# Expert groups run index by index, and the rows of the first eight tiles are gathered, added and normed among the last seven groups

## The chip, the cores and the metric

The kernel runs on one core of a Trainium2 chip. A core has five engines that work side by side and meet through semaphores: PE (TensorE, matmuls; its weight loads are PEld), DVE (VectorE), ACT (ScalarE), POOL (GpSimd) and SP (SyncE, which here only issues DMAs). Each engine runs its own instructions in the order in which they are written. The metric is the device time of one execution in microseconds; the median of several runs counts.

## What is computed

Input are 8192 rows (128 sequences of 64) of 128 numbers, and as many context rows. Four blocks follow each other: an attention on the context with 16 heads, an expert layer, a second attention on the context, and a feed-forward network with rounded weights and activations.

```python
x = x + tanh(g_xattn[0]) * attention0(layernorm(x), ctx)
x = x + tanh(g_ffn[0])   * experts(layernorm(x))
x = x + tanh(g_xattn[1]) * attention1(layernorm(x), ctx, mask)
x = x + tanh(g_ffn[1])   * ffn1(layernorm(x))
```

The expert layer sends every row to 2 of 8 experts:

```python
topw, topi = top_k(softmax(ln(x) @ router_w.T + router_b), 2)
topw = topw / sum(topw)
expert(e) = gelu(ln_e(x) @ w1[e].T + b1[e]) @ w2[e].T + b2[e]
out = sum over the two chosen experts e of topw[e] * expert(e)
```

## The kernel before, in words

A tile is 128 rows; there are NT = 64. X holds all of them in SBUF. Three functions follow each other, each a block with a barrier at its end.

**layer0** (first stage) runs attention 0 and the router, tile by tile in a loop over k. A row's two places among its experts' rows are counted as the tiles come, so that each expert's rows lie in the order of the tiles: expert e owns 8192 row places in the DRAM tensors xs (inputs) and ys (outputs), and slot holds the two places of every row. POOL scatters the rows to xs. At the stage's end DVE makes a table: owner[t] is the expert and row_group[t] the place of group t, a group being 2 tiles (256 rows) of one expert. There are NGR = 71 groups, the most that can be needed. Before, they run through all groups of expert 0, then of expert 1, and so on; left over ones are unused places.

**expert_groups** works the 71 groups in a software pipeline (helper pipelined: in step s each engine runs its stages for group s less the stage's lag; the first 16 steps and the last 7 to 9 are written out, between them is a loop). In step s PE runs turn(s), hidden(s-1), project(s-2); DVE runs take_x(s) (line 936), take_y(s-2) (line 942), and prepare, which is weight preparation in the first steps; ACT runs gelu; SP loads weights and rows of a group eight groups ahead; POOL runs store, which waits for take_y of its group (semaphore y_ready) and writes yg to ys (line 999). PE's turn(t) waits for take_x(t-1), since both use one PSUM buffer, psX. In the end POOL waits until all stores have landed (y_out), then comes the barrier.

**attention_ffn** (last stage) runs attention 1 and ffn1 in a loop over k. collect(t) on DVE (lines 1486, 1489, 1492) adds the two weighted expert rows of a tile to X and takes its statistics; it waits for fetch(t) on POOL (line 1758), two indirect DMAs (gathers) from ys. norm1 is a chain of 17 small operations that turns the statistics of a chunk of tiles (NORMS) into mean and rstd; layernorm(k) follows (line 1590). Then for tile k-1: PE's turn_x (line 1153), projections of K, Q and V, scores, DVE's add_bias (line 1596) and tops, POOL's shift, ACT's exps; and one step later DVE's sums, POOL's normalise. Tiles 0 and 1 are collected and normed ahead of the loop. In the loop two tiles are collected in a step until step 10, then one. fetch stands one step ahead of collect, behind normalise up to step 5 and ahead of it from step 6 on; each waits for a free place among the YR = 8 of yr. The ffn1 work of the first tiles sets in between steps 7 and 17.

## Time and profile before

| | |
|---|---|
| median of 3 runs | 1629.56 us (1624.83 to 1634.63) |
| profiled execution | 1629.41 us, its span 1627.7 us |
| mean granted TensorE clock | 0.964 |
| PE busy | 1479.9 us, 91% of the span |
| DVE busy | 1189.1 us, 73% |
| ACT busy | 989.3 us, 61% |
| POOL busy | 705.3 us, 43% |
| layer0 | 0 to about 444 us |
| expert_groups | about 444 to 733.5 us |
| attention_ffn | 733.5 to 1627.7 us |

Times in the trace count from the start of the span. "Idle before" is how long an engine had done nothing before an instruction, with the instruction or DMA that released it. A granted clock of 1.00 is 2.4 GHz, 0.50 is 1.2 GHz.

### The profile page before, as it was taken

What the parts mean: (1) busy time and instruction counts of PE and PEld (TensorE: products, weight loads), DVE (VectorE), ACT (ScalarE), POOL (GpSimd) and SP (SyncE); (2) the same over time, 40 slices, a digit from 0 to 9 for tenths busy, and PEclk for the clock granted to TensorE, in tenths of its full rate; (3) what the DMA queues carried; (4) which work ended last, traced back from release to release, by engine and by line L of the source; (5) the groups of instructions that cost most, each with busy time, mean ns of one, the idle gap of its engine ahead of it and who ended that gap; (6) DMA issues with size and microseconds to landing.
All of it is one profiled execution on the core that took longest, in us unless ns stands there. A gap on an engine that the chain in (4) does not pass through costs nothing.

```text
span 1627.7 us, 51864 instructions
## 1 busy us (share of the span) xinstructions
PE 1479.9 (91%) x20221; PEld 1222.4 (75%) x20221; DVE 1189.1 (73%) x3134; ACT 989.3 (61%) x1990; POOL 705.3 (43%) x605
## 2 busy tenths in 40 slices
PE   5999999999389999975899999999999999999988
PEld 2777777777279999974677777787877778878764
DVE  5788888898542222216799989989899899888875
ACT  3878787875134444432556666676766666667756
POOL 2335666676601111116675554454554544333410
PEclk9999999998589999997999999999999999999999
DMA  9999960001187777721110000000000000000000
GB/s 289 390 388 381 373 235 26 25 30 34 48 271 224 226 228 229 230 85 42 28 33 18 18 20 22 22 22 22 24 23 22 25 22 19 12 12 12 14 8 24
DMA packets 95626, 169.90 MB, mean 104 GB/s; under 512 B 11984, under 2 KB 43728, under 8 KB 95152
## 3 DMA queue, kind: packets, MB, share of 16 engines
q1 hardware_dynamic: 82800, 140.35, 26.4%
q0 software_dynamic: 11600, 26.10, 5.1%
q8 instruction: 155, 2.54, 0.7%
q10 hardware_dynamic: 1008, 0.40, 0.1%
q14 instruction: 63, 0.52, 0.1%
HBM read 75.71 MB, written 91.10 MB: 102 GB/s over the span
## 4 chain that ended last, share of the span: by engine, by line
DVE 19%; PE 15%; issue 10%; ACT 9%; POOL 2%; DMA 1%; ACTq 0%; DVEq 0%; POOLq 0%
PE L1psM L1218 5%; PE L1psS L1187 3%; DVE L1den L1607 3%; PE L1psY L1161 2%; DVE L1sc L1596 2%; DVE L1x L1486 2%; ACT L1KT L1349 1%; ACT L1OT L1375 1%; ACT L1sc L1365 1%; DVE L1hc L1637 1%; ACT L1hc L1396 1%; DVE L1hc L1646 1%; ACT L1qT L1420 1%; POOL L1yr L1758 1%; PE L1psF L1266 1%
## 5 line engine op out<-in xcount | busy, mean ns | idle before, releaser
L1349 ACT ACTIVATE L1KT<-L1psY 128x512 f32<-128x512 f32 x128 | 78.1, 610 | 252.0 <-PE L1psY L1161 251.3
L926 ACT ACTIVATE GhT<-GpsH,Gwx 128x256 f32<-128x256 f32 x284 | 118.8, 471 | 155.9 <-PE GpsH L894 154.6
L1743 POOL TENSOR_TENSOR L1sc<-L1sc,L1top 128x1024 f32<-128x1024 f32 x64 | 121.9, 1905 | 208.3 <-DVE L1top L1603 208.3
L1748 POOL TENSOR_TENSOR L1sc<-L1sc,L1rden 128x1024 f32<-128x1024 f32 x64 | 123.5, 1929 | 180.7 <-DVE L1rden L1612 180.6
L792 POOL TENSOR_TENSOR L0sc<-L0sc,L0top 128x1024 f32<-128x1024 f32 x64 | 121.6, 1901 | 153.5 <-DVE L0top L550 153.4
L942 DVE TENSOR_TENSOR Gyg<-GpsY,Gwx 128x256 f32<-128x256 f32 x71 | 30.1, 424 | 194.6 <-PE GpsY L902 194.6
L1161 PE MATMUL L1psY<-L1cx,L1WK 128*128 128x128 f32 x1024 | 137.2, 278 | 12.1 <-DMA L1cx<-in_ctxT 12.1
L999 POOL DMA_DIRECT2D rows_out<-Gyg x71 | 38.5, 542 | 246.7 <-issue 246.7
L1169 PE MATMUL L1psY<-L1xnT,L1WQ 128*128 128x128 f32 x1024 | 142.6, 283 | 0.0
L1758 POOL DMA_INDIRECT L1yr<-rows_out,slot x128 | 123.1, 962 | 39.4 <-issue 24.4
L902 PEld LDWEIGHTS GpsY<-Gwx,GhT 128*128 128x128 f32 x1136 | 137.5, 192 | 3.4
L798 POOL DMA_INDIRECT rows_in<-L0xr,slot x128 | 124.7, 974 | 34.5 <-issue 31.0
L902 PE MATMUL GpsY<-Gwx,GhT 128*128 128x128 f32 x1136 | 138.2, 275 | 0.0
L1176 PE MATMUL L1psY<-L1WV,L1cx 128*64 128x512 f32 x512 | 127.0, 614 | 10.1 <-ACT L1QT L1354 9.9
L894 PE MATMUL GpsH<-GxT,Gwx 128*128 128x256 f32 x568 | 135.5, 382 | 0.0
L1161 PEld LDWEIGHTS L1psY<-L1cx,L1WK 128*128 128x128 f32 x1024 | 126.1, 194 | 12.4 <-issue 12.2
L1169 PEld LDWEIGHTS L1psY<-L1xnT,L1WQ 128*128 128x128 f32 x1024 | 126.4, 193 | 6.2 <-ACT L1xnT L1344 0.4
L1218 PE MATMUL L1psM<-L1WO,L1OT 128*128 128x128 f32 x1024 | 130.8, 281 | 0.0
L1218 PEld LDWEIGHTS L1psM<-L1WO,L1OT 128*128 128x128 f32 x1024 | 120.3, 193 | 3.3
L894 PEld LDWEIGHTS GpsH<-GxT,Gwx 128*128 128x128 f32 x568 | 103.3, 192 | 11.3
L1596 DVE TENSOR_TENSOR L1sc<-L1psS,L1bias 128x1024 f32<-128x1024 f32 x64 | 78.3, 1223 | 32.7 <-PE L1psS L1187 32.6
L318 PE MATMUL L0psS<-L0KT,L0QT 32*64 32x256 f32 x1024 | 87.4, 410 | 14.6 <-ACT L0V L448 7.3
(266 smaller groups left out, 3660.7 us busy)
## 6 DMA issues: line engine op xcount, KB each, us to landing
Gwx<-in_experts SPq DMA_DIRECT2D x71, 579.0 KB, 4.1
rows_in<-L0zero SPq DMA_DIRECT2D x1, 33792.0 KB, 93.8
rows_out<-L0zero SPq DMA_DIRECT2D x1, 33792.0 KB, 191.0
Gxg<-rows_in SPq DMA_DIRECT2D x71, 128.0 KB, 3.6
...
```

Of the source, the lines that this page charges most:

```text
L792: nc.gpsimd.tensor_tensor(sc[:, t % 4, :, :], sc[:, t % 4, :, :], top[:, t % 2, :].unsqueeze(2).broadcast_to([P, H, S]), ALU.subtract).the ...
L798: nc.gpsimd.indirect_dma_start(xs, bass.IndirectOffsetOnAxis(ap=slot[:, t, k:k + 1].bitcast(U32), axis=0), xr[:, t % XR, :], None).then_in ...
L894: last = mm(psH[:, u, m, :], wx[:, w, m * P:(m + 1) * P], xT[:, u, :], start=True, stop=True)
L902: last = mm(psY[:, u, i, :], hT[:, u, m, i * P:(i + 1) * P], wx[:, w, o2 + m * D:o2 + (m + 1) * D], start=(m == 0), stop=(m == FM - 1))
L926: nc.scalar.activation(hT[:, u, m, :], psH[:, u, m, :], ACT.Gelu, bias=wx[:, w, ob1 + m:ob1 + m + 1]).then_inc(s["h_ready"], 1)
L1161: last = mm(psY[:, c, i * P:(i + 1) * P], WK[:, j * P:(j + 1) * P], cx[:, t % CR, :], start=True, stop=True)
L1169: last = mm(psY[:, c, i * P:(i + 1) * P], WQ[:, j * P:(j + 1) * P], xnT[:, t % 2, :], start=True, stop=True)
L1176: last = mm(psY[64 * p:64 * p + 64, b, :], cx[:, t % CR, 64 * b:64 * b + 64], rhs, start=True, stop=True)
L1218: last = mm(psM[:, 1, :], OT[:, t % 2, i, :], WO[:, i, :], start=(i == 0), stop=(i == HP - 1))
L1743: nc.gpsimd.tensor_tensor(sc[:, t % SR, :, :], sc[:, t % SR, :, :], broad(top[:, t % 2, :]), ALU.subtract).then_inc(s["shifted"], 1)
L1748: nc.gpsimd.tensor_tensor(sc[:, t % SR, :, :], sc[:, t % SR, :, :], broad(rden[:, t % 2, :]), ALU.mult).then_inc(s["probs_ready"], 1)
L1758: nc.gpsimd.indirect_dma_start(yr[:, t % YR, k, :], None, ys, bass.IndirectOffsetOnAxis(ap=slot[:, t, k:k + 1].bitcast(U32), axis=0)).then ...
```

## The change

1. **Order of the groups.** The table now runs through the first group of all experts, then the second of all, and so on. It is found in another way: partition p of SBUF stands for one pair of expert and index, counts how many groups come ahead of it, and a one-hot row and four matmuls spread the result (spread, spread_ps). What doesn't depend on the counts is prepared in set_table, in step k = 8 of layer0. Rows of the first eight tiles lie in the first places of each expert, so they are written by early groups.
2. **First eight tiles.** EARLY = 8. In steps of groups 64 to 70 POOL runs fetch behind store: tiles 0 and 1 with group 64, then one tile for each group. DVE runs collect behind take_y of the same group. After the last one DVE runs the 17 norm operations on the eight tiles at once.
3. **End of expert_groups.** POOL's wait for the landed stores moves to the start of its part of attention_ffn.
4. **attention_ffn** starts at layernorm(0). Collects of tiles 8 and up begin in step 1, two in each of the steps 1 to 6 and one from step 7 on; NORMS is (0, 8), (8, 16), (16, 24) and so on, where it was (0, 2), (2, 4), (4, 6), (6, 8), (8, 12), (12, 16) and then by eights.

The core of the diff:

```diff
+EARLY = 8
...
+            pe.wait_ge(s["spread"], 2)
+            for j in range(2):
+                dst = psR[:, 128 * j:128 * j + NGR]
+                for h in range(2):
+                    last = mm(dst, values4[:, 2 * j + h, :], onehot[:, h, :], start=(h == 0), stop=(h == 1))
+            last.then_inc(s["spread_ps"], 1)
...
+            def set_table():
+
+                link(vec.tensor_reduce(pair[:, 0:1], before[:], AX.X, ALU.add))
+                link(vec.tensor_scalar(pair[:, 0:1], pair[:, 0:1], -1.0, P - 1.0, ALU.mult, ALU.add))
+                vec.tensor_scalar(pair[:, 1:2], pair[:, 0:1], float(P), None, ALU.add)
+                for c in range(3):
+                    ins = vec.tensor_scalar(thirds[:, c:c + 1], pair[:, 0:1], float(EG * (c + 1)), None, ALU.is_ge)
+                link(ins)
+                link(vec.tensor_reduce(expert[:, 0:1], thirds[:], AX.X, ALU.add))
+                vec.scalar_tensor_tensor(index[:], expert[:, 0:1], -float(EG), pair[:, 0:1], ALU.mult, ALU.add)
+                link(vec.tensor_scalar(expert[:, 1:2], expert[:, 0:1], float(P // EG), None, ALU.add))
+                for h in range(2):
+                    vec.tensor_scalar(coef[:, h, :], group_no[:, 0:E], expert[:, h:h + 1], None, ALU.is_lt)
+                    vec.tensor_scalar(same[:, h, :], group_no[:, 0:E], expert[:, h:h + 1], -1000.0, ALU.is_equal, ALU.mult)
+                    vec.tensor_copy(values4[:, h, :], pair[:, h:h + 1].broadcast_to([P, P]))
+                    ins = vec.tensor_copy(values4[:, 2 + h, :], expert[:, h:h + 1].broadcast_to([P, P]))
+                link(ins)
+                link(vec.tensor_tensor(coef[:], coef[:], same[:], ALU.add))
...
+                if k == LO:
+                    set_table()
...
-            link(vec.tensor_tensor_scan(ends[:], ones[:, 0:E], groups[:], 0.0, ALU.mult, ALU.add))
-            numbers = group_no[:].unsqueeze(2).broadcast_to([P, NGR, E])
-            link(vec.tensor_tensor(past[:], ends[:].unsqueeze(1).broadcast_to([P, NGR, E]), numbers, ALU.is_le))
-            link(vec.tensor_reduce(ownerf[:], past[:], AX.X, ALU.add))
-            vec.tensor_scalar(owner[:], ownerf[:], float(E - 1), None, ALU.min).then_inc(s["table_step"], 1)
+            vec.tensor_scalar(more[:], groups[:], index[:, 0:1], None, ALU.is_gt)
+            link(vec.tensor_scalar(until[:], groups[:], index[:, 0:1], None, ALU.min))
+            vec.tensor_tensor(chosen8[:], coef[:], more[:].unsqueeze(1).broadcast_to([P, 2, E]), ALU.mult)
+            link(vec.tensor_reduce(ahead[:], until[:], AX.X, ALU.add))
+            link(vec.tensor_reduce(place[:], chosen8[:], AX.X, ALU.add))
+            link(vec.tensor_scalar(place[:], place[:], ahead[:, 0:1], 1000.0, ALU.add, ALU.add))
+            for h in range(2):
+                vec.tensor_scalar(onehot[:, h, :], group_no[:], place[:, h:h + 1], None, ALU.is_equal).then_inc(s["spread"], 1)
+            link(vec.tensor_reduce(total[:], groups[:], AX.X, ALU.add))
+            link(vec.tensor_scalar(extra[:], group_no[:], total[:, 0:1], float(E * EG), ALU.subtract, ALU.add))
+            link(vec.scalar_tensor_tensor(extra[:], extra[:], float(E * EG), extra[:], ALU.is_ge, ALU.mult))
+            dve.wait_ge(s["spread_ps"], 1)
+            vec.tensor_scalar(owner[:], psR[:, 128:128 + NGR], 0.0, None, ALU.add).then_inc(s["table_step"], 1)
             steps3[0] += 1
-            link(vec.tensor_tensor(past[:], past[:], groups[:].unsqueeze(1).broadcast_to([P, NGR, E]), ALU.mult))
-            link(vec.tensor_reduce(startf[:], past[:], AX.X, ALU.add))
-            link(vec.scalar_tensor_tensor(startf[:], startf[:], -1.0, group_no[:], ALU.mult, ALU.add))
-            link(vec.scalar_tensor_tensor(row_group[:], ownerf[:], float(XROWS // (GE * P)), startf[:], ALU.mult, ALU.add))
+            link(vec.tensor_tensor(row_group[:], psR[:, 0:NGR], extra[:], ALU.add))
...
+
+            def collect(t, u, z4, w):
+
+                for i in early_tiles(t):
+                    dve.wait_ge(early_in[i], 32)
+                    link(vec.scalar_tensor_tensor(x1[:, i % 2, :], yr[:, i, 0, :], weight[:, i, 0:1], X[:, i, :], ALU.mult, ALU.add))
+                    link(vec.scalar_tensor_tensor(X[:, i, :], yr[:, i, 1, :], weight[:, i, 1:2], x1[:, i % 2, :], ALU.mult, ALU.add))
+                    link(vec.bn_stats(stats1[:, i, :], X[:, i, :]))
+            pipelined(dve, NGR, [(0, take_x), (2, take_y), (2, collect), (1, prepare)], turns=8, first=16)
...
+            for _ in range(3):
+                link(vec.scalar_tensor_tensor(b, y, -0.5, y, ALU.mult, ALU.mult))
+                link(vec.scalar_tensor_tensor(b, b, 1.0, v, ALU.mult, ALU.mult))
+                link(vec.scalar_tensor_tensor(y, b, 1.5, y, ALU.add, ALU.mult))
...
+            def fetch(t, u, z4, w):
+
+                for i in early_tiles(t):
+                    if i == 0:
+                        for v in range(2):
+                            pool.wait_ge(y_out[v], 16 * (LAST_GROUPS // 2 - 4))
+                    for k in range(2):
+                        nc.gpsimd.indirect_dma_start(yr[:, i, k, :], None, ys,
+                                                     bass.IndirectOffsetOnAxis(ap=slot[:, i, k:k + 1].bitcast(U32), axis=0)
+                                                     ).then_inc(early_in[i], 16)
+            pipelined(pool, NGR, [(0, store), (0, fetch)], turns=8)
...
-        NORMS = [(0, 2), (2, 4), (4, 6), (6, 8), (8, 12), (12, 16)] + [(i, i + 8) for i in range(16, NT, 8)]
-        FIRST_FETCHES = 4
+        rows_in = early["in"]
+
+
+        NORMS = [(0, EARLY)] + [(i, i + 8) for i in range(EARLY, NT, 8)]
         collects = {}
-        for t in range(2, NT):
-            k = 0 if t < 4 else max(1 + (t - 4) // 2, t - 13)
-            collects.setdefault(k, []).append(t)
-        fetches = {}
-        for k, ts in collects.items():
-            fetches.setdefault(k - 1, []).extend(t for t in ts if t >= FIRST_FETCHES)
+        for t in range(EARLY, NT):
+            collects.setdefault(max(1 + (t - EARLY) // 2, t - 13), []).append(t)
+        fetches = {k - 1: ts for k, ts in collects.items()}
...
-            for t in range(2):
-                collect(t)
-            for i in range(NORM_OPS):
-                norm1(0, i)
...
-                wait(pool, s["x_mid"], t - YR + 1)
+                wait(pool, s["x_mid"], t - YR + 1 - EARLY)
...
-            for t in range(FIRST_FETCHES):
-                fetch(t)
+            for u in range(2):
+                pool.wait_ge(early["out"][u], 16 * ((NGR + 1 - u) // 2))
```

The places that move. DVE in the last written-out steps of expert_groups, before (take_x and take_y in turn, then take_y alone; Gy_out0 and Gy_out1 count the landed stores):

```order
L936 TENSOR_SCALAR GxT<-GpsX,Gwx 128x256 [waits Gh_ps,Gw_in5,Gx_ps]
L942 TENSOR_TENSOR Gyg<-GpsY,Gwx 128x256 [waits Gy_out1,Gy_ps]
L936 TENSOR_SCALAR GxT<-GpsX,Gwx 128x256 [waits Gh_ps,Gw_in6,Gx_ps]
L942 TENSOR_TENSOR Gyg<-GpsY,Gwx 128x256 [waits Gy_out0,Gy_ps]
L942 TENSOR_TENSOR Gyg<-GpsY,Gwx 128x256 [waits Gy_out1,Gy_ps]
L942 TENSOR_TENSOR Gyg<-GpsY,Gwx 128x256 [waits Gy_out0,Gy_ps]
L834 UNCONDITIONAL_BRANCH
```

and in the change, from take_x(66) on:

```order
L989 TENSOR_SCALAR GxT<-GpsX,Gwx 128x256 [waits Gh_ps,Gw_in2,Gx_ps]
L995 TENSOR_TENSOR yg<-GpsY,Gwx 128x256 [waits y_out0,Gy_ps]
L1049 SCALAR_TENSOR_TENSOR x1<-yr,weight,X 128x128 [waits early_in0]
L1050 SCALAR_TENSOR_TENSOR X<-yr,weight,x1 128x128 [waits Gprep_step]
L1051 BN_STATS stats1<-X 128x6 [waits Gprep_step]
L1049 SCALAR_TENSOR_TENSOR x1<-yr,weight,X 128x128 [waits early_in1,Gprep_step]
L1050 SCALAR_TENSOR_TENSOR X<-yr,weight,x1 128x128 [waits Gprep_step]
L1051 BN_STATS stats1<-X 128x6 [waits Gprep_step]
L989 TENSOR_SCALAR GxT<-GpsX,Gwx 128x256 [waits Gw_in3,Gh_ps,Gx_ps,Gprep_step]
L995 TENSOR_TENSOR yg<-GpsY,Gwx 128x256 [waits y_out1,Gy_ps]
L1049 SCALAR_TENSOR_TENSOR x1<-yr,weight,X 128x128 [waits early_in2]
```

Between take_y(64) and take_x(67) now stand the adds and statistics of two tiles, each waiting for its gathers; with each later group one tile.

POOL at the end of expert_groups, before:

```order
L998 TENSOR_LOAD row_group [waits Gy_ready]
L998 ISA x2
L999 ISA
L999 DMA rows_out<-Gyg 128x256
L834 UNCONDITIONAL_BRANCH [waits Gy_out1,Gy_out0]
L1736 UNCONDITIONAL_BRANCH [waits barrier_Pool_Activation_PE_DVE_SP_gather]
L1758 DMA L1yr<-rows_out,slot 128x128 x12
```

and in the change, at group 64:

```order
L1073 TENSOR_LOAD row_group [waits Gy_ready]
L1073 ISA x2
L1074 ISA
L1074 DMA rows_out<-yg 128x256
L1084 DMA yr<-rows_out,slot 128x128 [waits y_out1,y_out0]
L1084 DMA yr<-rows_out,slot 128x128 x3
L1073 TENSOR_LOAD row_group [waits Gy_ready]
L1073 ISA x2
L1074 ISA
L1074 DMA rows_out<-yg 128x256
L1084 DMA yr<-rows_out,slot 128x128 x2
```

The gathers of tiles 0 and 1 (four), then two for each tile, stand behind the store of a group and so behind its wait for Gy_ready; the wait for y_out0 and y_out1 has left the block's end and stands ahead of the first gather, with a count of stores that ended long ago.

DVE at the start of attention_ffn, before:

```order
L1676 MEMSET L1nround 128x1
L1677 MEMSET L1nround 128x1
L1678 TENSOR_SCALAR L1identb<-ident 128x128
L1679 TENSOR_SCALAR L1identh<-ident 128x128
L1486 SCALAR_TENSOR_TENSOR L1x1<-L1yr,weight,X 128x128 [waits L1rows_in0]
L1489 SCALAR_TENSOR_TENSOR X<-L1yr,weight,L1x1 128x128 [waits L1x_one]
L1492 BN_STATS L1stats1<-X 128x6 [waits L1x_mid]
L1486 SCALAR_TENSOR_TENSOR L1x1<-L1yr,weight,X 128x128 [waits L1rows_in1]
L1489 SCALAR_TENSOR_TENSOR X<-L1yr,weight,L1x1 128x128 [waits L1x_one]
L1492 BN_STATS L1stats1<-X 128x6 [waits L1x_mid]
L1497 SCALAR_TENSOR_TENSOR L1mean1<-L1stats1 128x2 [waits L1x_mid_stats]
L1499 SCALAR_TENSOR_TENSOR L1nv1<-L1stats1 128x2 [waits L1norm1_step]
```

and in the change:

```order
L1753 MEMSET L1nround 128x1
L1754 MEMSET L1nround 128x1
L1755 TENSOR_SCALAR L1identb<-ident 128x128
L1756 TENSOR_SCALAR L1identh<-ident 128x128
L1667 TENSOR_SCALAR L1xn<-X,mean1,rstd1 128x128
L1565 SCALAR_TENSOR_TENSOR x1<-yr,weight,X 128x128 [waits early_in0]
L1568 SCALAR_TENSOR_TENSOR X<-yr,weight,x1 128x128 [waits L1x_one]
L1571 BN_STATS stats1<-X 128x6 [waits L1x_mid]
L1565 SCALAR_TENSOR_TENSOR x1<-yr,weight,X 128x128 [waits early_in1]
L1568 SCALAR_TENSOR_TENSOR X<-yr,weight,x1 128x128 [waits L1x_one]
L1571 BN_STATS stats1<-X 128x6 [waits L1x_mid]
L1667 TENSOR_SCALAR L1xn<-X,mean1,rstd1 128x128
```

The first layernorm (L1xn) now stands right behind the constants; before, two tiles and 17 norm operations stand ahead of it.

## Rows read from the trace of the kernel before

**Rows 1.** stretches: length; PE, PEld, DVE, ACT, POOL busy us; granted clock; DMA

```profile
80.00:90.00 10.00, 9.73 (x144) 7.82 (x141) 7.76 (x18) 8.17 (x20) 3.41 (x2) 1.00 1.03 386
...
690.00:700.00 10.00, 10.00 (x74) 9.51 (x74) 2.04 (x5) 4.60 (x12) 1.62 (x3) 1.00 0.74 205
740.00:745.00 5.00, 0.00 (x0) 0.00 (x0) 3.33 (x18) 0.00 (x0) 3.78 (x5) 0.50 0.22 52
...
850.00:860.00 10.00, 8.47 (x181) 7.83 (x180) 9.72 (x18) 4.62 (x9) 6.23 (x6) 1.00 0.09 22
```

**Rows 2.** timeline of one expert group: start us, us, engine, line, operation, idle before

```profile
707.18 0.42 DVE L942 TENSOR_TENSOR Gyg<-GpsY,Gwx 128x256 f32<-128x256 f32 x1 [2.86 <-PE GpsY L902]
...
707.52 0.53 DVE L936 TENSOR_SCALAR GxT<-GpsX,Gwx 128x256 f32<-128x256 f32 x1
...
708.92 1.95 PE L902 MATMUL GpsY<-Gwx,GhT 128*128 128x128 f32 x16
...
710.91 0.42 DVE L942 TENSOR_TENSOR Gyg<-GpsY,Gwx 128x256 f32<-128x256 f32 x1 [2.86 <-PE GpsY L902]
```

**Rows 3.** timeline, the last two groups: take_y on DVE, store on POOL

```profile
721.88 0.42 DVE L942 TENSOR_TENSOR Gyg<-GpsY,Gwx 128x256 f32<-128x256 f32 x1 [3.09 <-PE GpsY L902]
723.59 0.54 POOL L999 DMA_DIRECT2D rows_out<-Gyg  x1 [2.96 <-issue]
723.67 0.42 DVE L942 TENSOR_TENSOR Gyg<-GpsY,Gwx 128x256 f32<-128x256 f32 x1 [1.36 <-PE GpsY L902]
725.38 0.54 POOL L999 DMA_DIRECT2D rows_out<-Gyg  x1 [1.25 <-issue]
```

**Rows 4.** the stores of the expert groups (L999), from issue to landing

```profile
DMA to landing us min/median/max: 2.0/3.9/5.4
```

**Rows 5.** timeline of the start of the last stage

```profile
733.72 0.06 DVE L1676 MEMSET L1nround<- 128x1 f32 x1 [9.63 <-PEq L834]
...
734.40 1.01 POOL L1758 DMA_INDIRECT L1yr<-rows_out,slot  x1 [8.48 <-POOLq L834]
...
735.69 2.04 PE L1161 MATMUL L1psY<-L1cx,L1WK 128*128 128x128 f32 x8 [12.06 <-DMA L1cx<-in_ctxT]
735.72 0.97 POOL L1758 DMA_INDIRECT L1yr<-rows_out,slot  x1 [0.30 <-issue]
...
738.42 0.35 DVE L1486 SCALAR_TENSOR_TENSOR L1x<-L1yr,weight,X 128x128 f32<-128x128 f32 x1 [3.93 <-DMA L1yr<-rows_out,slot]
...
739.20 0.29 DVE L1492 BATCH_NORM_STATS2 L1stats<-X 128x6 f32<-128x128 f32 x1
...
742.18 0.16 DVE L1497 SCALAR_TENSOR_TENSOR L1mean<-L1stats 128x2 f32<-128x2 f32 x1
...
745.33 0.16 DVE L1516 SCALAR_TENSOR_TENSOR L1rstd<-L1nv,L1rstd 128x2 f32<-128x2 f32 x1
...
748.14 0.48 PE L1153 MATMUL L1psM<-ident,L1xn 128*128 128x128 f32 x1 [10.40 <-DVE L1xn L1590]
...
755.36 1.23 DVE L1596 TENSOR_TENSOR L1sc<-L1psS,L1bias 128x1024 f32<-128x1024 f32 x1 [1.51 <-PE L1psS L1187]
```

**Rows 6.** the gathers of the last stage (L1758), from issue to landing

```profile
DMA to landing us min/median/max: 2.4/2.6/4.2
```

**Rows 7.** timeline, end of the first stage: DVE's last, POOL's last scatter, next stage

```profile
431.57 0.23 DVE L786 TENSOR_TENSOR weight<-weight,L0m 128x64 f32<-128x64 f32 x1
...
439.81 0.96 POOL L798 DMA_INDIRECT rows_in<-L0xr,slot  x1 [0.30 <-DMA rows_in<-L0xr,slot]
444.94 1.28 ACT L926 ACT_TABLE_LOAD   x1 [14.56 <-PEq L109]
```

**Rows 8.** timeline of DVE's add_bias, once a step (tiles 5, 8, 9)

```profile
816.65 1.22 DVE L1596 TENSOR_TENSOR L1sc<-L1psS,L1bias 128x1024 f32<-128x1024 f32 x1 [1.38 <-PE L1psS L1187]
...
853.37 1.21 DVE L1596 TENSOR_TENSOR L1sc<-L1psS,L1bias 128x1024 f32<-128x1024 f32 x1
...
864.28 1.22 DVE L1596 TENSOR_TENSOR L1sc<-L1psS,L1bias 128x1024 f32<-128x1024 f32 x1 [2.18 <-PE L1psS L1187]
```

More of the change, by code:

```diff
@@ L93, in build @@
         ys = nc.dram_tensor("rows_out", (SLOTS, D), F32, kind="Internal").ap()
+        early = {"yr": kept("yr", [P, EARLY, 2, D]), "x1": kept("x1", [P, 2, D]), "stats": kept("stats1", [P, NT, 6]),
+                 "mean": kept("mean1", [P, NT]), "rstd": kept("rstd1", [P, NT]), "nv": [kept(f"nv{i}", [P, NT]) for i in range(3)],
+                 "yg": kept("yg", [P, 2, GE, D]), "out": [keep.enter_context(nc.semaphore(f"y_out{u}")) for u in range(2)],
+                 "in": [keep.enter_context(nc.semaphore(f"early_in{t}")) for t in range(EARLY)]}
         passed = keep.enter_context(nc.semaphore("passed"))
@@ L168, in layer0 @@
         xr = sb("xr", [P, XR, D])
-        groups, ends, past = sb("groups", [P, E]), sb("ends", [P, E]), sb("past", [P, NGR, E])
-        ownerf, startf = sb("ownerf", [P, NGR]), sb("startf", [P, NGR])
+        groups, total, extra = sb("groups", [P, E]), sb("total", [P, 1]), sb("extra", [P, NGR])
+        pair, thirds, index, expert = sb("pair", [P, 2]), sb("thirds", [P, 3]), sb("index", [P, 1]), sb("expert", [P, 2])
+        coef, same, chosen8 = sb("coef", [P, 2, E]), sb("same", [P, 2, E]), sb("chosen8", [P, 2, E])
+        until, more, ahead, place = sb("until", [P, E]), sb("more", [P, E]), sb("ahead", [P, 1]), sb("place", [P, 2])
+        onehot, values4 = sb("onehot", [P, 2, NGR]), sb("values4", [P, 4, P])
         W = [sb(f"W{i}", [P, HP, P]) for i in range(3)]
@@ L852, in expert_groups @@
         x_in = [sem(f"x_in{w}") for w in range(XB)]
-        y_out = [sem(f"y_out{u}") for u in range(2)]
+        y_out = early["out"]
         o2, ob2, ob1, oln = F, 2 * F, 2 * F + D, 2 * F + D + FM
@@ L1000, in store, with attention_ffn @@
                                yg[:, u:u + 1, :, :].rearrange("p o i d -> p o (i d)")).then_inc(y_out[u], 16)
-            pipelined(pool, NGR, [(0, store)], turns=8)
-            for u in range(2):
-                pool.wait_ge(y_out[u], 16 * ((NGR + 1 - u) // 2))
-def attention_ffn(nc, a, X, ident, gate, att, ffn, weight, slot, ys, out):
+            def fetch(t, u, z4, w):
[8 more added lines that the diff above has]
+            pipelined(pool, NGR, [(0, store), (0, fetch)], turns=8)
+def attention_ffn(nc, a, X, ident, gate, att, ffn, weight, slot, ys, early, out):
     with ExitStack() as ctx:
@@ L1035, in attention_ffn @@
         OT = sb("OT", [P, 2, HP, P])
[L1036 to L1038 removed]
+        stats2 = sb("stats2", [P, NT, 6])
+        mean2, rstd2 = sb("mean2", [P, NT]), sb("rstd2", [P, NT])
+        nv = early["nv"] + [sb(f"nv{i}", [P, NT]) for i in range(3, 6)]
         xd = sb("xd", [P, 2, G4, D])
```

59 lines of the change are left out of this document (35 added, 24 removed).

## Prediction

> **What bounds the kernel now.** I read the busy shares by stretch first, then the timeline of the expert groups, then that of the first tiles of the last stage.
>
> By stretch [rows 1]: at 690 to 700 us, in the expert groups, PE is busy 10.00 of 10 us and DVE 2.04; at 740 to 745 us, at the start of the last stage, PE does nothing and its granted clock is 0.50; at 850 to 860 us DVE is busy 9.72 of 10 and PE 8.47. So the expert groups are PE's, the join of two stages is nobody's, and the first tiles of the last stage are shared between DVE and POOL.
>
> In the groups a step is 3.73 us (710.91 less 707.18) and DVE's two instructions follow each other: take_y at 707.18, take_x of the next step at 707.52, then DVE idles 2.86 us until PE is done [rows 2]. A turn of group t on PE needs take_x of group t-1, so PE can run one step ahead of DVE and no further. That slack of 2.86 us is all that new work on DVE may use.
>
> At the join [rows 3, 5]: the last take_y ends at 724.09, its store is issued at 725.38 and lands 3.9 us later by the median [rows 4], and the next stage begins at 733.72. There POOL gathers, DVE adds and norms two tiles, and only at 748.14 can PE transpose the first normed tile; it had waited 10.40 us. The first scores reach DVE at 755.36.
>
> **The eight fetches among the groups.** After its store of group 64 POOL issues four gathers (tiles 0, 1), after each of the stores 65 to 70 two. On DVE the adds of a tile stand right behind take_y of the same group, with take_x of the next step behind them. But POOL's store waits for that very take_y, and the gathers stand behind the store. So DVE waits for something that cannot have begun. From the end of take_y: 1.29 us until the store begins (724.09 to 725.38) and 0.54 for it [rows 3]; 0.30 us between two issues and 1.32 from one gather to the next (734.40, 735.72); 2.70 from the second gather's start to DVE's add (735.72 to 738.42) [rows 5]. That is 6.15 us. The three operations of the tile take 1.07 (738.42 to 739.20, and 0.29) [rows 5]: 7.22. Then take_x 0.53 and take_y 0.42 [rows 2], whose inputs are ready, since PE had 8 us for a step of 3.73: 8.17 us for a step. The first of them carries two tiles, 2.5 us more of gathers: 10.67. The last two steps have no take_x: 7.64 each. From take_y of group 64 to that of group 70: 10.67 + 3 x 8.17 + 2 x 7.64 = 50.5 us. Now it is 723.67 less 707.18, and one step of 3.73 more: 20.2. **Loss 30.2 us.** The landing of a gather is 2.4 to 4.2 us [rows 6]; over seven waits that makes 28 to 41, and I take the 2.70 of a gather that DVE waited for just so. PE at the lower clock does not add to it as long as a doubled step, 7.5 us, fits into 8.17.
>
> The Trainium skill, page "DMA: Bandwidth & Descriptors", section on the anatomy of a DMA on the gpsimd path, puts one such DMA at about 2.0 us plus its bytes at 436 GB/s, an estimate of 2.15 us for 64 KB. The trace has 2.4 at least. By the page's figure seven waits would be some 4 us shorter in all, and the result 1644 us.
>
> **The join.** After the last take_y DVE still waits for tile 7 (7.22 us) and runs 17 small operations on eight tiles; on two tiles they take 3.31 (742.18 to 745.49) [rows 5], and they are so small that their width hardly shows. That is 10.5 us, and by then the last store (1.29 + 3.9) has landed, so that taking POOL's wait out of this block gains nothing. Then the passage to the next stage: 4.4 us after the store's landing at 729.3 now, 2.9 to 6.3 with the landing at its ends [rows 4]; at the passage before, 2.5 (the last scatter at 439.81, with 2.6 for its landing as a gather has, to 444.94) [rows 6, 7]. I take 3.5. So 14.0 us against 9.6 now (724.09 to 733.72): **loss 4.4** (3.4 to 7.2).
>
> **The start of the last stage.** The first layernorm needs nothing any more. PE transposes it behind its first eight K matmuls, which begin at 735.69 and take 2.04 [rows 5], so at about 737.8 instead of 748.14. **Gain 10.3.** Everything up to 755.36 follows PE's own work and moves with it. DVE now waits for tiles 8 and 9 between layernorm 0 and 1; by the pace of the same gathers (from 734.40, 1.25 each) it is done some 8.3 us after the stage's start, and the first scores come after 11.3, so that is covered; uncovered, it would cost up to the 4 us of one landing.
>
> **Fewer tiles behind it.** Before, loop steps 1 to 10 each collect two tiles, now only steps 1 to 6. From step 6 on POOL issues its gathers ahead of normalise. With four of them a step takes 12.2 us (816.65 to 853.37 is three steps), with two it took 10.9 (853.37 to 864.28) [rows 8]. Steps 6 to 9 now have two: 4 x 1.3 = 5.2. An add of a tile (1.07) less on DVE in steps 7 to 10 is worth nothing to 4 us; I take 1. Four chunks of 17 norm operations are gone from steps 0 to 11; DVE waits for gathers in the early ones, so most of that was free; bounds 0 and 4, taken 2. **Gain 8** (3 to 14).
>
> **The table.** The new set_table puts 18 small DVE operations, about 3.7 us at 0.2 each, into one step of the first stage. There PE is busy 9.73 of 10 and DVE 7.76 [rows 1], so DVE has 2.2 us of idle time in 10 to give it back from, and PE hardly any. **Loss 2** (0 to 3.7). The rewritten end of the table, one PE product in it, stays behind POOL's scatters: DVE ends at 431.80, the last scatter begins at 439.81 [rows 7]. Without that cover its length would count, about 1 us more than now. The order of the groups changes which weights are loaded, not how many: each group loads its own in both kernels, eight ahead.
>
> **Sum.** 30.2 + 4.4 + 2 - 10.3 - 8 = +18.3 us on the profiled execution's own 1629.41, which is 0.15 us from the median of the runs: 1647.7 us, rounded to 1648.
>
> **Rivals.**
> - *A, the waits are hidden, faster.* If the rows of a tile were in SBUF within the 2.86 us of DVE's idle time, PE would lose nothing. The join would be 1.07 + 3.31 + 3.5 = 7.9 against 9.6. Then -10.3 - 8 + 2 - 1.7 = -18.0: 1611.4 us. For it: DVE is busy only 2.04 of 10 us there. Against it: the point from which it decides is a landing 1.8 us behind take_y, and the store alone begins after 1.29 [rows 3]. 0.06.
> - *B, all small terms on the good side.* Landings of 2.4 (28), join 3.4, table 0, start 10.3 and 14 behind it: +7.1, about 1636.5 us, no measurable change. For it: DVE at 9.72 of 10 would give back all that is taken off it. 0.12.
> - *C, the gathers land late.* Behind a 128 KB store that needs 3.9 us itself [rows 4] a gather may take the 4.2 of its slowest: seven times 1.5 more, 1658 us; the clock, 0.50 after PE's pause [rows 1], would then stretch the steps as well. 0.15.
> - *D, the change doesn't do what it says at the start:* the first scores still wait for gathers (tiles 8, 9), the 10.3 don't come: 1658 us. Against it: layernorm 0 stands ahead of that wait. 0.03.
>
> The forecast keeps 0.64. The range of 1636 to 1660 takes in the forecast with its bounds, C, D and most of B; A and some of the rest are left out. A measurement here can tell 0.5%, 8.1 us, from no change, that is 1621.4 to 1637.7. Faster by more: A, 0.06. Within: B and a sliver of the forecast, 0.13. Slower: 0.81.
>
> **What would show it.** DVE's first add of tiles 2 to 7 should follow take_y by 6.2 us with "DMA yr" as what it waited for, PE's groups 66 to 70 should come every 8.2 us instead of 3.7, and PE's granted clock may fall there. The stage should begin 14 us after the last take_y, and the first scores 11.3 us after that instead of 21.6. Steps 6 to 9 should take under 11 us. I am wrong if PE shows no gaps in the last groups, or if the last stage shortens by more than 25 us.

## The result, and the profile after

| | before | changed |
|---|---|---|
| median, measured together | 1632.10 us (1624.83 to 1635.06) | 1649.76 us (1648.35 to 1658.96) |
| ratio | | 1.0116, 95% interval 1.008 to 1.0152 |
| once more, on another occasion (e6) | 1629.30 us | 1651.87 us, ratio 1.0154 (1.0118 to 1.019) |
| profiled execution, span | 1627.7 us | 1649.1 us |
| mean granted TensorE clock | 0.964 | 0.958 |
| PE, DVE busy | 1479.9, 1189.1 us | 1490.2, 1179.5 us |

The changed kernel is slower by 17.7 us in the first comparison and by 22.6 in the second. Its span is 21.4 us longer.

**The groups.** Timeline of DVE and POOL in the changed kernel from group 64 on (start, length, engine, line, operation, idle time before it and what ended that); it answers to [rows 2, 3].

```profile
707.60 0.42 DVE L995 TENSOR_TENSOR yg<-GpsY,Gwx 128x256 f32<-128x256 f32 x1 [2.85 <-PE GpsY L955]
709.31 0.54 POOL L1074 DMA_DIRECT2D rows_out<-yg  x1 [3.13 <-issue]
710.16 1.02 POOL L1084 DMA_INDIRECT yr<-rows_out,slot  x1 [0.31 <-issue]
711.48 0.97 POOL L1084 DMA_INDIRECT yr<-rows_out,slot  x1 [0.30 <-issue]
...
714.17 0.35 DVE L1049 SCALAR_TENSOR_TENSOR x<-yr,weight,X 128x128 f32<-128x128 f32 x1 [6.14 <-DMA yr<-rows_out,slot]
...
716.65 0.35 DVE L1049 SCALAR_TENSOR_TENSOR x<-yr,weight,X 128x128 f32<-128x128 f32 x1 [1.41 <-DMA yr<-rows_out,slot]
...
717.75 0.54 DVE L989 TENSOR_SCALAR GxT<-GpsX,Gwx 128x256 f32<-128x256 f32 x1
718.21 0.42 DVE L995 TENSOR_TENSOR yg<-GpsY,Gwx 128x256 f32<-128x256 f32 x1
719.96 0.59 POOL L1074 DMA_DIRECT2D rows_out<-yg  x1 [5.01 <-issue]
...
724.78 0.35 DVE L1049 SCALAR_TENSOR_TENSOR x<-yr,weight,X 128x128 f32<-128x128 f32 x1 [6.15 <-DMA yr<-rows_out,slot]
...
726.34 0.41 DVE L995 TENSOR_TENSOR yg<-GpsY,Gwx 128x256 f32<-128x256 f32 x1
```

Read it as a circle: take_y (L995), then the store, then the gathers, then DVE's add (L1049) with 6.14 us of waiting ahead of it, and only behind that take_x (L989), which PE needs. PE's own rows in the same stretch show who pays:

```profile
718.44 0.66 PE L938 MATMUL GpsX<-ident,Gxg 128*128 128x128 f32 x2 [7.14 <-DVE GxT L989]
718.89 3.62 PE L947 MATMUL GpsH<-GxT,Gwx 128*128 128x256 f32 x8
722.31 2.17 PE L955 MATMUL GpsY<-Gwx,GhT 128*128 128x128 f32 x16
726.57 0.41 PE L938 MATMUL GpsX<-ident,Gxg 128*128 128x128 f32 x2 [2.09 <-DVE GxT L989]
726.82 1.89 PE L947 MATMUL GpsH<-GxT,Gwx 128*128 128x256 f32 x8
```

PE stood still for 7.14 us and came back at the lower clock (the eight matmuls of L947 take 3.62 us there and 1.89 at full clock). take_y of group 70 begins at 757.67, 50.07 us behind that of group 64; before it was 20.22.

What DVE's adds of the eight tiles (L1049) waited for, in us and times:

```profile
  DMA yr<-rows_out,slot: 44.0, 8
```

And the gathers of the same tiles (L1084), from issue to landing:

```profile
DMA to landing us min/median/max: 2.5/2.6/3.0
```

DVE waited 44.0 us in eight waits. The landing of [rows 6] was 2.4, 2.6 and 4.2.

**The join and the start of the last stage**, which answer to [rows 5]:

```profile
764.08 0.35 DVE L1049 SCALAR_TENSOR_TENSOR x<-yr,weight,X 128x128 f32<-128x128 f32 x1 [5.98 <-DMA yr<-rows_out,slot]
...
768.18 0.17 DVE L1066 SCALAR_TENSOR_TENSOR rstd<-nv,rstd 128x8 f32<-128x8 f32 x1
770.02 0.06 DVE L1753 MEMSET L1nround<- 128x1 f32 x1 [1.68 <-PEq L877]
...
771.91 2.05 PE L1240 MATMUL L1psY<-L1cx,L1WK 128*128 128x128 f32 x8 [23.77 <-DMA L1cx<-in_ctxT]
...
773.75 0.42 PE L1232 MATMUL L1psM<-ident,L1xn 128*128 128x128 f32 x1
...
780.55 1.23 DVE L1673 TENSOR_TENSOR L1sc<-L1psS,L1bias 128x1024 f32<-128x1024 f32 x1 [2.29 <-PE L1psS L1266]
```

The stage begins 11.93 us after the last take_y has ended (758.09), before it was 9.63. The first scores reach DVE 10.53 us after that, before 21.64. PE's transpose of the first normed tile (L1232) follows the K matmuls at once.

**The whole path.** The difference of the two traces at the same instruction adds up to the result:

| from | to | changed less before |
|---|---|---|
| start | take_y of group 64 (707.60 against 703.45) | +4.15 |
| take_y of group 64 | take_y of group 70 | +29.85 |
| | start of the last stage | +2.3 |
| | first scores at DVE | -11.1 |
| first scores | scores of tile 10 | -7.4 |
| tile 23 | tile 25 | +3.5 |
| tile 25 | end | 0.1 |
| sum | | +21.4 |

Between tiles 10 and 23 nothing changes. The fourth and fifth rows are the gain, the second is the price, and the first and the sixth were not understood from this trace alone. The experiments are on these three: the second, the first and the sixth.

### The profile page after: what moved, and what is told of

The parts are those of the page before. It is cut to its first block, busy times and chain, and to the rows that moved or that the text cites. A ratio compares the mean times of both kernels' runs of the same rounds, so it can differ in the third digit from the quotient of the medians.

```text
span 1649.1 us, 51836 instructions
## 1 busy us (share of the span) xinstructions
PE 1490.2 (90%) x20229; PEld 1231.7 (75%) x20229; DVE 1179.5 (72%) x3089; ACT 986.7 (60%) x1990; POOL 705.1 (43%) x605
## 4 chain that ended last, share of the span: by engine, by line
PE 18%; DVE 15%; ACT 9%; issue 9%; POOL 1%; DMA 1%; ACTq 0%; DVEq 0%
PE L1psM L1297 5%; PE L1psS L1266 3%; PE L1psY L1240 3%; DVE L1den L1684 2%; ACT L1OT L1454 1%; ACT L1KT L1428 1%; ACT L1sc L1444 1%; DVE L1sc L1673 1%; ACT L1qT L1499 1%; ACT L1hc L1475 1%; DVE L1hc L1723 1%; DVE L1hc L1714 1%; PE L1psF L1345 1%; PE L1psF L1363 1%; DVE x L1565 1%
## 5 line engine op out<-in xcount | busy, mean ns | idle before, releaser
L995 DVE TENSOR_TENSOR yg<-GpsY,Gwx 128x256 f32<-128x256 f32 x71 | 30.1, 424 | 178.9 <-PE GpsY L955 177.1
L1074 POOL DMA_DIRECT2D rows_out<-yg x71 | 38.7, 546 | 258.4 <-issue 258.4
L947 PE MATMUL GpsH<-GxT,Gwx 128*128 128x256 f32 x568 | 139.0, 389 | 1.5 <-DVE GxT L989 1.5
L1831 POOL DMA_INDIRECT yr<-rows_out,slot x112 | 107.9, 964 | 34.3 <-issue 19.4
L947 PEld LDWEIGHTS GpsH<-GxT,Gwx 128*128 128x128 f32 x568 | 105.5, 196 | 13.8 <-DVE GxT L989 1.7
```

The lines of the kernel that those rows point to most:

```text
L947: last = mm(psH[:, u, m, :], wx[:, w, m * P:(m + 1) * P], xT[:, u, :], start=True, stop=True)
L1831: nc.gpsimd.indirect_dma_start(yr[:, t % YR, k, :], None, ys, bass.IndirectOffsetOnAxis(ap=slot[:, t, k:k + 1].bitcast(U32), axis=0)).then ...
```

## Experiments on the waits among the groups

**e3, twice as many gathers.** Two more gathers to an unused buffer ahead of each tile's own:

```diff
...
+                    if i > 0:
+                        pool.wait_ge(early["spared"], 32 * i)
+                    for k in range(2):
+                        nc.gpsimd.indirect_dma_start(early["spare"][:, k, :], None, ys,
+                                                     bass.IndirectOffsetOnAxis(ap=slot[:, i, k:k + 1].bitcast(U32), axis=0)
+                                                     ).then_inc(early["spared"], 16)
```

> The changed kernel with two more gathers, to a spare buffer, ahead of each tile's two. Theory: the wait of DVE is paid one for one, 2 x 1.25 = 2.5 us more for each of the eight tiles, so +20 us on the changed kernel, 1670 us, ratio to before 1.024; a step of the last groups is 10.6 us instead of 8.1. Rival (the waits are mostly hidden behind PE, and the loss comes from elsewhere): under +8 us.

Measured: 1672.95 us, ratio 1.0262 (1.023 to 1.0294). A step with one tile grew from 8.1 to between 10.5 and 10.8 us. take_y of group 64 to group 70 took 67.93 us, 17.9 more for 14 further gathers, 1.28 each, and tile 7 behind it waits 2.7 us longer. POOL issues these gathers 1.25 us apart, so the wait for the spare buffer that the edit adds shows no gap. Every gather issued ahead of the one that DVE waits for is paid for by PE. The waits are on the path, one for one.

**e2, DVE's adds behind all groups.** The gathers stay where they are.

```diff
-            pipelined(dve, NGR, [(0, take_x), (2, take_y), (2, collect), (1, prepare)], turns=8, first=16)
+            pipelined(dve, NGR, [(0, take_x), (2, take_y), (1, prepare)], turns=8, first=16)
+            for t in range(LAST_GROUPS, NGR):
+                collect(t, 0, 0, 0)
```

> The changed kernel, but DVE adds all eight tiles behind the last take_y; POOL's gathers stay where they are, behind the stores. Theory: with no wait for a gather ahead of take_x, PE's groups are back at 3.73 us, 29.9 us come back; behind the last take_y DVE adds seven tiles (7.5 us, 6 of them in the wait for tile 7), tile 7, the norm chain: the join is 12 to 14 us as now. Total 1650.7 - 29.9 + 0 to 2 = 1621 to 1623 us, ratio to before 0.994 to 0.996. Rival 2 (POOL's gathers between the stores hold up the stores and so take_y, whatever DVE does): the groups stay slow, the time stays above 1640. Rival 3 (only the start of the last stage is slower): no change from 1650.

Measured: 1625.52 us against 1632.62, ratio 0.9949 (0.9921 to 0.9977). The groups keep their 3.73 us, though POOL gathers all through them (take_y of group 64 at 715.80):

```profile
715.80 0.42 DVE L995 TENSOR_TENSOR yg<-GpsY,Gwx 128x256 f32<-128x256 f32 x1 [2.85 <-PE GpsY L955]
719.53 0.42 DVE L995 TENSOR_TENSOR yg<-GpsY,Gwx 128x256 f32<-128x256 f32 x1 [2.86 <-PE GpsY L955]
...
736.03 0.42 DVE L995 TENSOR_TENSOR yg<-GpsY,Gwx 128x256 f32<-128x256 f32 x1 [1.36 <-PE GpsY L955]
736.37 0.34 DVE L1049 SCALAR_TENSOR_TENSOR x<-yr,weight,X 128x128 f32<-128x128 f32 x1
...
749.83 0.06 DVE L1755 MEMSET L1nround<- 128x1 f32 x1 [1.44 <-PEq L877]
```

So neither the gathers' DMA traffic nor POOL's work slows a group; DVE's place in line did. The adds, 8.9 us of them, now stand uncovered in the join, which is 13.4 us.

**e4, gathers ahead of the store, adds one group later.** POOL fetches before it stores, so the gathers no longer stand behind its wait for take_y. DVE adds a tile behind take_y of the next group; tile 6 and 7 are added behind the last.

```diff
-                for i in early_tiles(t):
+                tiles = early_tiles(t - 1) if isinstance(t, int) else []
+                if isinstance(t, int) and t == NGR - 1:
+                    tiles = tiles + early_tiles(t)
+                for i in tiles:
...
-            pipelined(pool, NGR, [(0, store), (0, fetch)], turns=8)
+            pipelined(pool, NGR, [(0, fetch), (0, store)], turns=8)
```

> The changed kernel with the gathers of a group's step ahead of POOL's wait for take_y and store, and DVE's adds one group later (tile 7 and tile 6 both behind the last take_y). Theory: no wait in the groups (+0 to 3 us where POOL with 4.1 us of work for a step falls behind 3.73), the join shrinks by the 3 to 4 us that tile 7 was waited for: 1650.7 - 29.9 + 1 - 3.5 = 1618 us, ratio to before 0.992. Rival 2 (gathers on POOL delay the stores): above 1630.

Measured: 1621.20 us, ratio 0.9941 (0.991 to 0.9972). Group 64 to group 70 took 20.49 us, 0.27 more than before the change. The adds as one group, in which 4.6 us stand where the changed kernel has 44.0:

```profile
L1052 DVE SCALAR_TENSOR_TENSOR x<-yr,weight,X x8: 343/352/352, 713.4 to 734.6; 128x128 f32<-128x128 f32 x8
its engine sat idle before it (us, times) until:
  DMA yr<-rows_out,slot: 4.6, 4
```

The join is 10.73 us, 1.2 less than in the changed kernel, and the first scores come 9.56 us after it. The idea of the change is worth having; the place in DVE's queue was the fault.

## Experiments on the table and on the first stage

**e1, the new table alone**, in the kernel before:

> The kernel before with the new table alone: groups index by index, nothing fetched early. Theory (the loss sits in DVE's waits for the early gathers): the expert groups keep their step of 3.73 us, only set_table costs something in step 8 of the first stage, some 2 to 4 us, so the time is that of before plus 2 to 4 us (ratio 1.000 to 1.003). Rival 1 (the new order of the groups itself makes the last groups or the weight loads slow): about +20 us already here, ratio 1.012, and DVE's step in the last groups over 4 us.

The edit is the first part of the front's diff (layer0) and nothing else. Measured: 1634.33 us against 1632.62, ratio 1.0018 (0.9993 to 1.0043). The new order of the groups costs nothing: from group 0 to group 70 this kernel stays the same 4.15 us behind the one before.

**e5, e7 and e6, on one chip:** e4 with set_table behind the first stage's loop, e4 as it is, and the changed kernel as it is.

```diff
-                if k == LO:
-                    set_table()
+            set_table()
             dve.wait_ge(s["route_ps"], route_jobs(STEPS))
```

> Gathers issued ahead of the store, adds one group later (as in the version with gathers ahead of the stores), and set_table moved from step 8 of the first stage to behind that stage's loop. There POOL's scatters end some 7 us behind DVE's table, so its 18 small operations should be hidden. If the 2 to 4 us that the table costs are set_table's in its step, this runs 2 to 3 us below the same kernel with set_table in step 8, about 1618 us where before has 1630, ratio 0.992 to before. If they come from the new order of the groups or from chance in the clock, the two are alike (ratio 0.994).

> Gathers ahead of the store and adds one group later, set_table in step 8 as in the change, once more beside the others on the same chip. Ratio to before 0.992 to 0.996. It differs from the version with the late table in set_table's place alone: 2 to 3 us above it if set_table costs what was estimated, within 1 us of it if it costs nothing.

> The changed kernel as it is, once more, beside the two versions on the same chip. Time 1650 us, ratio to before 1.010 to 1.014. The waits of the last seven groups should again be 5.9 to 6.3 us each, take_y of group 64 to that of group 70 50 us. If the stretches at a lower granted clock in the first stage (at 45 to 50 and 65 to 70 us in the first execution) and at tiles 24 and 25 of the last stage belong to the kernel, they stand in the same places; if they are chance, they stand elsewhere, and the 3.5 us that were lost at tiles 24 and 25 are not lost there again.

Measured, with 1629.30 us for the kernel before: e5 1614.14 us, 0.9906 (0.9884 to 0.9928); e7 1623.88 us, 0.9958 (0.9933 to 0.9984); e6 1651.87 us, 1.0154. Moving 18 small operations gave 9.7 us, not 2 to 3. The difference of the two traces has two parts: 9.7 us by take_y of group 0 (6.8 of them by the scores of tile 10 in the first stage), and 3.5 us at tiles 24 and 25.

Of what e6 was to decide: its stretches at a lower clock in the first stage stand elsewhere than in the first execution of the same kernel, so these are chance; its loss at tiles 24 and 25 is there again, so that one is not.

The first part. DVE in the changed kernel's step 8:

```profile
59.11 0.27 DVE L753 TENSOR_REDUCE L0pair<-L0before 128x1 f32<-128x128 f32 x1
...
61.63 0.18 DVE L768 TENSOR_TENSOR L0coef<-L0coef,L0same 128x16 f32<-128x16 f32 x1
61.84 1.23 DVE L559 TENSOR_TENSOR L0sc<-L0psS,L0bias 128x1024 f32<-128x1024 f32 x1
```

The same kernel by stretches of 5 us (length; PE, PEld, DVE, ACT, POOL busy; granted clock; DMA):

```profile
55.00:60.00 5.00, 4.76 (x72) 3.50 (x71) 3.15 (x16) 3.94 (x10) 1.90 (x1) 1.00 1.04 394
60.00:65.00 5.00, 3.70 (x56) 2.77 (x57) 4.83 (x18) 4.14 (x9) 0.47 (x1) 0.90 1.04 390
65.00:70.00 5.00, 5.00 (x31) 3.75 (x23) 3.70 (x9) 2.10 (x7) 2.61 (x2) 0.50 1.04 392
```

set_table holds DVE for 2.7 us. The scores of the tile behind it come 2.7 us later in every execution with set_table there (eight of them), and 1.2 us of that is back one tile later. PE, which had been busy 4.76 of 5 us, is busy 3.70 of the next 5, and then its granted clock is 0.50. Such a stretch, beginning between 63 and 70 us, followed in six of those eight executions (not in e1 and e6); in the six without set_table there (before, e5, e9 to e12) none stands in that place. It costs another 2.3 to 9.7 us by the scores of tile 10. So the price of set_table is 1.2 to 1.5 us in every execution, and a slower stretch most of the time. That the stall brings the stretch about is what six against none suggest; no run forced a stall of another size.

**e9, the same on the changed kernel:**

> The changed kernel with set_table moved behind the first stage's loop, and nothing else. In three executions of versions with set_table in step 8, it held DVE for 2.7 us at about 59 us, PE had gaps there, and a stretch at a granted clock of 0.50 followed in most; scores at tile 9 came 3.7 to 6.7 us later than in before, and none later in the one version without it. Theory: a gain of 4 to 8 us on the changed kernel, time 1643 to 1647 us. Rival: set_table costs its own 1.5 us and the rest is chance: 1649 us.

Measured: 1646.99 us against 1634.19, ratio 1.0087 (1.0063 to 1.011), where the changed kernel had 1.0116 and 1.0154. The changed kernel was not timed beside it. The theory holds in its direction: 5 to 11 us by the ratios, though the interval overlaps that of the first comparison. In the traces it is 3.4 us at the groups and 3.5 at tiles 24 and 25.

**What belongs to neither kernel.** The first five tiles differ by 0 to 6 us between executions of the same code (scores of tile 5 at 51.57 us in e5, 57.81 in e2). The profile puts the granted clock at 1.00 there, but PE's matmuls don't agree with it. Here is e2 by a stretch, then its score matmuls at 40 to 50 us, those at 73 to 83 us, where its granted clock is 0.50, and those of e5 at 40 to 50 us:

```profile
45.00:50.00 5.00, 4.91 (x52) 3.55 (x54) 2.48 (x8) 4.00 (x10) 1.90 (x1) 1.00 1.05 408
...
L326 PE MATMUL L0psS<-L0KT,L0QT x28: 626/681/684, 40.2 to 49.6; 32*64 32x256 f32 x28
...
L326 PE MATMUL L0psS<-L0KT,L0QT x16: 626/655/684, 76.3 to 79.2; 32*64 32x256 f32 x16
...
L326 PE MATMUL L0psS<-L0KT,L0QT x32: 374/385/425, 40.1 to 46.1; 32*64 32x256 f32 x32
```

So PE ran at its lower clock there, for longer in e2. By these matmuls the full clock came by 40 us in seven executions (before, changed, e4, e5, e7, e11, e12), by 48 in e1, e6 and e9, and by 56 in e2, e3, e8 and e10; their scores of tile 5 come 0 to 1.2, 2.5 to 2.8 and 5.6 to 6.1 us behind those of before. The 1.2 is that of changed and e4, which have a stretch at 0.50 from 47 to 50 us. No run tells what decides between the three.

The end of the first stage has its own part in the 4.15 us. At the scores of its last tile the changed kernel is only 1.25 us behind: it was 5.2 behind at tile 10, and three short stretches at the lower clock that the kernel before has (at 91, 183 and 275 us) are missing in it. The other 2.65 us come between that tile and take_y of group 0. First before, then changed:

```profile
400.00:405.00 5.00, 4.92 (x80) 4.17 (x78) 3.51 (x24) 1.65 (x3) 3.83 (x4) 0.86 0.14 44
...
400.00:405.00 5.00, 4.92 (x47) 4.26 (x46) 2.64 (x17) 1.41 (x2) 3.33 (x4) 0.50 0.13 43
```

The changed kernel has 0.50 from 388 to 460 us without a break, before has 1.00 from 401 to 408. e3, e4 and e12 have the new table too and a break there, and from the last tile to take_y of group 0 they take 0.4 to 0.9 us less than before. So this part is not the table's.

## Experiments on the loss at tiles 24 and 25

My first reading of the changed kernel's trace was a lower clock there (0.73 at 1075 to 1080 us). But PE had waited 2.75 us for DVE before the clock fell, so the clock may be a consequence. What the five losing executions (changed, e3, e4, e6, e7) share is this pair on POOL and DVE, here of the changed kernel:

```profile
1069.84 1.90 POOL L1821 TENSOR_TENSOR L1sc<-L1sc,L1rden 128x1024 f32<-128x1024 f32 x1 [3.02 <-DVE L1rden L1689]
1069.94 2.08 DVE L1639 TENSOR_SCALAR L1xi<-L1xd 128x512 bf16<-128x512 f32 x1 [0.18 <-issue]
...
1073.60 0.38 PE L1363 MATMUL L1psF<-F_W,L1qT 128*128 128x128 bf16 x4 [2.75 <-DVE L1hc L1723]
```

The same pair in e5, which doesn't lose:

```profile
1031.93 0.36 DVE L1641 TENSOR_SCALAR L1xi<-L1xd 128x512 bf16<-128x512 f32 x1
...
1032.10 1.95 POOL L1823 TENSOR_TENSOR L1sc<-L1sc,L1rden 128x1024 f32<-128x1024 f32 x1 [3.02 <-DVE L1rden L1691]
```

Where DVE's xi begins 0.17 us ahead of POOL's normalise it takes 0.36 us; where it begins 0.10 us behind, it takes 2.08 and ends 0.28 us after normalise does. normalise waits for rden, and xi stands right behind rden in DVE's queue, so a delay of xi by less than 0.3 us decides which is first. What the 0.18 us of "issue" ahead of the late xi are, no run shows. The Trainium skill, page "SBUF — State Buffer", section "Who interferes with whom", states that a tensor_scalar of DVE can run in a mode that uses ports shared with GpSimd, and that whichever of the two issues first then keeps them for its whole instruction while the other blocks. These rows agree. The other way round the price is small: where xi is first, normalise takes 1.95 or 2.02 us beside it (13 of the 14 in the changed kernel), and 1.90 or 1.91 in e8 below, where the two never meet. The rows show who waits beside whom; that it is the port is the page's.

**e8, the small operations ahead of rden**, in the changed kernel:

```diff
                 if tv is not None:
                     sums(tv)
-                    invert(tv)
                 small(k, 3)
+                if tv is not None:
+                    invert(tv)
```

> The changed kernel, and in the last stage DVE's small operations of the fourth place in a step (xi, the rounded inputs of ffn1, is one of them) stand ahead of the reciprocal rden instead of behind it. In the changed kernel xi of the group after tile 23 began 0.10 us behind POOL's normalise and took 2.08 us instead of 0.36; that normalise waits for rden, so with xi ahead of rden it can't begin first. Theory: xi takes 0.36 us everywhere, the 3.5 us that were lost at tiles 24 and 25 (difference to before from +17.8 to +21.2 us at the scores) are not lost, and the time is 1647 us, up to 3 us above that for rden coming later in the other steps. Rival: the loss at tiles 24 and 25 comes from a lower clock there; then it stays, whatever xi takes.

Measured: 1643.74 us against 1634.19, ratio 1.0056 (1.003 to 1.0082), where the changed kernel had 1.0116 and 1.0154. Tiles 24 and 25 lose nothing, and this moved more than was expected: from tile 10 to tile 60 it gains 8.0 us on the kernel before, in jumps of 1.3 us some eight tiles apart. At each jump the same meeting had been there, with a tiny operation. The changed kernel:

```profile
1150.29 1.90 POOL L1821 TENSOR_TENSOR L1sc<-L1sc,L1rden 128x1024 f32<-128x1024 f32 x1 [2.29 <-DVE L1rden L1689]
1150.34 1.89 DVE L1590 TENSOR_SCALAR L1rstd<-L1nv 128x4 int32<-128x4 int32 x1
```

The same tile in e8:

```profile
1152.39 0.17 DVE L1590 TENSOR_SCALAR L1rstd<-L1nv 128x4 int32<-128x4 int32 x1
1152.47 0.25 DVE L1689 RECIPROCAL L1rden<-L1den 128x16 f32<-128x16 f32 x1
```

Four numbers a partition take 1.89 us when POOL has begun 0.05 us earlier, and 0.17 when it has not. It happens seven times in each of the ten traces without this edit, and never in the four with it (e8 and e10 to e12). The kernel before has it too:

```profile
1129.15 1.90 POOL L1748 TENSOR_TENSOR L1sc<-L1sc,L1rden 128x1024 f32<-128x1024 f32 x1 [2.29 <-DVE L1rden L1612]
1129.19 1.89 DVE L1511 TENSOR_SCALAR L1rstd<-L1nv 128x4 int32<-128x4 int32 x1
```

**e11, this edit alone, in the kernel before:**

> The kernel before, with DVE's small operations of the fourth place in a step ahead of the reciprocal rden, and nothing of the change. In the trace of before, one operation on 128x4 integers (the first guess of rstd, line 1511) takes 1.88 us instead of 0.17 seven times in the last stage, each time beside POOL's normalise, which began some 0.05 us ahead of it; in the changed kernel it is the same seven times, and none where the small operations stood ahead. Theory: POOL's normalise holds this operation up, whatever the change; then the gain on before is the same 8 us as on the changed kernel's last stage, ratio 0.995, time some 1625 us where before has 1632. Rival: the gain belongs to the changed kernel's last stage with its other collects; then this one is within 2 us of before.

Measured: 1617.27 us against 1633.33, ratio 0.991 (0.9891 to 0.993). The theory holds and was too modest. In the trace, 12.7 us are gained from the first scores of the last stage to the last, 4.4 by tile 10 and 8.3 behind it. The 4.4 are of the same kind, with other operations. In before, four norm operations on 2 or 4 numbers a partition take 1.86 to 2.73 us beside POOL's work (L1507 at 777.05, 802.72 and 851.59, L1509 at 825.63), and in e11 none takes more than 0.60. The first of them:

```profile
776.99 1.91 POOL L1748 TENSOR_TENSOR L1sc<-L1sc,L1rden 128x1024 f32<-128x1024 f32 x1 [4.27 <-DVE L1rden L1612]
777.05 1.87 DVE L1507 SCALAR_TENSOR_TENSOR L1nv<-L1nv 128x2 f32<-128x2 f32 x1
```

Another 4.6 lie ahead of the last stage, where the code is the same: that part is chance (before's execution had three short stretches at a lower clock, at 90, 180 and 275 us, each 1.36 us of loss, and this one had none).

**e10 and e12, all three corrections together:** e5 with this edit.

> Gathers ahead of the store, adds one group later, set_table behind the first stage's loop, and DVE's small operations ahead of rden. The version without the last of these had no long xi in its execution, so the two should be alike within 3 us: 1614 us, ratio to before 0.990. If it is faster than that version by more than 3 us, the executions of it that were timed had long xi in part of them; if slower, the later rden costs more than the short xi gives.

> Gathers ahead of the store, adds one group later, set_table behind the first stage's loop, small operations ahead of rden, once more, beside the kernel before with the last of these alone. Ratio to before 0.982 to 0.988, and 10 to 18 us below the kernel before with small operations ahead: that difference is what the change's idea gives without its waits.

Measured: e10 1608.77 us against 1634.19, ratio 0.9843 (0.9818 to 0.9867); e12 1606.78 us against 1633.33, ratio 0.9851 (0.9825 to 0.9876). e10 was expected at e5's 0.990; it is better, for the reason that e8 had shown. e12 is 10.5 us below e11: that is what gathering, adding and norming the first eight tiles early gives once nothing waits for it. It is the fastest version here.

## Why the prediction was right

Predicted were 1648 us and a loss; measured were 1649.76 and a loss. The cause was right, and the closeness of the total is partly luck, as the last two steps below show. By its steps:

- **The waits (+30.2 predicted, +29.85 in the trace).** The cause, its place and its size. The add follows the end of take_y by 6.15 us (714.17 less 708.02), a step takes 8.1 us (718.21, 726.34, 734.37), the first 10.61, the last two 7.75 and 7.49. Rival A, that the waits are hidden, is ruled out by the 44.0 us, and rival C, late landings, did not come: 3.0 us at most. e3 and e4 show it from both sides: more gathers, longer waits; no wait behind take_y, no loss. By the Trainium skill, page "DMA: Bandwidth & Descriptors", section on the anatomy of a DMA on the gpsimd path, such a gather would be an estimated 2.15 us; these took 2.5 at least and 2.6 by the median, and the trace's own 2.7 gave the right sum.
- **PE's clock** fell in every other step and cost nothing, since a step at the lower clock still fits into 8.1 us. So it was said.
- **The join (+4.4 predicted, +2.3).** The term that was mis-sized. DVE's part was right: its norm operations end at 768.35, 10.26 us after take_y (10.5 predicted). The passage was put at 3.5 and took 1.7. I had read it from two passages in which the last DMA was still to land; here it had landed some 3 to 5 us earlier (issued at 759.41; its line lands in 3.8 us by the median and 5.9 at most). Other versions with the early norm have 1.44 (e2), 2.07 (e4) and 2.83 (e3).
- **The start (-10.3 predicted, -11.1).** K matmuls first, transpose right behind; rival D, that the first scores still wait, did not come. DVE did wait for tiles 8 and 9 (3.72 and 1.23 us), hidden as predicted.
- **Fewer tiles (-8 predicted, -7.4 at tile 10).** Steps 6 to 9 took 10.78, 10.79, 10.78 and 11.12 us, as said. But the reason given was only in part the right one. The three steps with four gathers took 12.03, 12.16 and 12.53 us in before, and in e11, with the same four gathers, 10.78, 12.11 and 10.70. From the first scores to those of tile 10 before took 121.09 us, e11 116.72 and the changed kernel 113.68. The step ahead of them took 1.1 more in e11. So a good part of the 1.3 us a step that the prediction laid to the gathers were DVE operations held up beside POOL, four in before's steps up to tile 9 and none of them in the changed kernel, which norms in other chunks. Fewer tiles on top of that are worth 2 to 4 us: e8, e10 and e12, which have e11's order too, take 113.05, 114.76 and 113.61. That the term came out at 7.4 is in part luck. Of it, 3.5 us were lost again at tiles 24 and 25, by xi and normalise. That was in no term, and no row that I had read shows it.
- **The table (+2 predicted).** 1.5 us of it came as worked out, a stall that DVE's idle time gives back in part. What the sum left out is PE's clock behind the gap, 2.5 us by tile 10 in this execution. The 4.15 us by which the changed kernel's first stage was longer are not this alone: 1.2 lie ahead of set_table, 3.9 were given back by stretches that only before had, and 2.65 lie behind the last tile, which e3, e4 and e12 don't lose. Moving set_table (e5 against e7) gives 9.7 us by the medians. The term's upper bound of 3.7 was too low.

The errors partly cancel, and that they do is luck: join 2.1 less, start 0.8 less, table 2.2 more, tiles 0.6 and 3.5 more make +3.1 us on the sum of 18.3 (with 0.3 of the waits to the good), which is the span's 21.4. The two comparisons by medians gave 17.7 and 22.6, so the 1.8 us between 1648 and 1649.76 say less than they seem to.
